# Moving a kernel's query and key loads to another queue, and splitting the work of its last tile in two halves

## The chip, the cores and the metric

The kernel runs on one core of one Trainium2 chip. The metric is the device time of one execution in microseconds (us), the median of several executions. The engines are TensorE (PE; PEld is its weight load), VectorE (DVE), ScalarE (ACT), GpSimd (POOL) and SyncE (SP), each with its own instruction queue; DMA transfers are issued from the queues of SP and GpSimd.

## The reference

One transformer layer over 2,048 tokens of 128 features, in fp32: attention with 16 heads and a feed-forward part, both with a layer norm before and after.

```python
x = x + _layernorm(attn(_layernorm(x)))
x = x + _layernorm(ffn(_layernorm(x)))

# attn: 16 heads, 8 content and 4 rotary dimensions a head
Q = concatenate([Qc, rope(Qr)]);  K = concatenate([Kc, rope(Kr)])
scores = clip(einsum('bhqd,bhkd->bhqk', Q, K), -80, 80)
weights = softmax(where(causal, scores, -inf) / sqrt(12))
attn = einsum('bhqk,bhkd->bhqd', weights, V).reshape(...) @ W_O

# ffn: hidden size 512, ternary weights with a scale per output
h = silu(tlin(x, w1)) * tlin(x, w2)
h = gelu(tlin(h, h1));  h = gelu(tlin(h, h2))
out = tlin(h, w3)
```

## The kernel before

The tokens are in four tiles of 512 (t = 0 to 3), a tile in four blocks of 128. The heads are in four groups of four, called quads. The program is written out by hand, one instruction stream for each engine, with semaphores between them.

**Projection** (to about 35 us). Queries and keys are computed and split in a high and a low part. SP stores quad zero's parts to DRAM (`store_q`, `store_k`), and they are loaded back in the layout that the scores want: `q_st` holds the queries of one quad for four tiles, `k_st` the keys. `load_q` is two DMAs, `load_k` four. Then SP stores the parts of quads one, two and three, 32 DMAs each (L414, L420), with a wait for each quad's landing (`rest_out`), and the feed-forward weights `w_all` after quad one's (L444 to L446).

**Attention** (about 35 to 305 us). Each quad is a list of steps (`STEPS`): for tile t all key blocks up to the diagonal. A step is the scores of four heads (L1074), the exponential from PSUM on ScalarE (L631), the clip on VectorE (L802, L811, L812; the softmax's own bounds are applied after the exponential), and the product with the values (L1095, `weigh`, three steps later). The quads run through a hardware loop, apart from the first and last steps (`quads`). While quad q runs, GpSimd issues the loads of quad q + 1 (L478 for queries, L486 for keys): a tile of queries or a group of keys may be overwritten once the last scores that read it are done. Between them it stages the values (`v_stage`, L491). TensorE waits for both loads ahead of a tile's first scores (L1057, L1059). VectorE also looks through `w_all` for low bits in some steps (`largest_lo`, L835), which decides between two forms of the feed-forward products.

**Feed-forward** (about 300 us to the end). A planned order of products (`FFN_PLAN`) pipelines one tile's last products with the next tile's first. `product` (L1175) adds for each of four blocks k the high and the low part of the activation; ScalarE writes a gelu twice (L683 `gf`, L684 `g2h`, the rounded high part), VectorE subtracts them to the low part (L960). The stage `down` ends the tile: ScalarE copies it with a scale to `y_sb` (L673; it lies in `attn`), TensorE turns it (`turn_output`, L979), VectorE takes statistics (`output_stats`: L695, L701, L704), GpSimd the power -1/2 (`inverse_root`, L472), and the result is centred, scaled and added to `x1`. For tiles zero to two GpSimd does these last three; for the last tile VectorE does them (L709, L972). SP then stores the tile (L451).

Of the kernel before, what the change touches and what calls it, by code (L numbers as in the profile page):

```python
# [23 lines left out]
F32 = mybir.dt.float32  # L24
F32R = mybir.dt.float32r
I32 = mybir.dt.int32
ALU = mybir.AluOpType
# [3 lines left out]
D = 128  # L31
# [110 lines left out]
def build(nc, x, wdown, wup, table, ident, mask, wo, w12, h12, w3, scales, out):  # L142
    with ExitStack() as ctx:
# [99 lines left out]


# [40 lines left out]
        q_in = [sem(f"q_in{t}") for t in range(NT)]  # L285
        v_in = sem("v_in")
# [35 lines left out]
        o_out = sem("o_out")  # L322

        block = ctx.enter_context(nc.Block())

# [65 lines left out]
        def _(sp):  # L391
# [41 lines left out]

            sp.wait_ge(k_in[NT - 1], 16 * 2 * PARTS)
            sp.wait_ge(q_in[NT - 1], 16 * 2)
            for quad in range(1, NQ):
# [6 lines left out]
                if quad == 1:  # L443
                    sp.dma_start(w12s, w12.rearrange("g p m -> p g m")).then_inc(ffnw_in, 16)  # L444
                    sp.dma_start(w3s, w3.rearrange("(k p) m -> p k m", p=128)).then_inc(ffnw_in, 16)
                    sp.dma_start(h12s, h12.rearrange("g (k p) m -> p g k m", p=128)).then_inc(ffnw_in, 16)  # L446

# [8 lines left out]
            sp.wait_ge(o_ready, NT + 1)  # L456
            store(NT - 1)
            sp.wait_ge(o_out, 16 * NT)
# [3 lines left out]
        def _(pool):  # L462
# [10 lines left out]

            def load_q(quad, t):

                for a in range(2):
                    src = q_dram[t][quad, :, :, 2 * a:2 * a + 2].rearrange("d i h n -> (d i) (h n)")
                    pool.dma_start(q_st[HALF * a:HALF * a + ROWS, t, :],  # L478
                                   src.unsqueeze(1).to_broadcast([DQK * PARTS, PARTS, 2 * TILE])).then_inc(q_in[t], 16)

            def load_k(quad, t):

                for a in range(2):
                    for j in range(PARTS):
                        src = k_dram[t][quad, j, :, 2 * a:2 * a + 2].rearrange("d h n -> d (h n)")
                        pool.dma_start(k_st[HALF * a + j:HALF * a + ROWS:PARTS, t, :],  # L486
                                       src.unsqueeze(1).to_broadcast([DQK, PARTS, 2 * TILE])).then_inc(k_in[t], 16)
# [16 lines left out]
            for t in range(NT):  # L504

                pool.wait_ge(parts_out[t], 16 * OUTS)
                load_k(0, t)
                load_q(0, t)
                first_quad_values(t)
# [6 lines left out]
            for q in range(NQ - 1):  # L516

                pool.wait_ge(rest_out, q * (16 * OUTS * NT) + 16 * OUTS * NT)
                for t in range(NT - 1):
                    pool.wait_ge(scores_done, q * (NHALF) + HALVES[LAST[t]])  # L520
                    load_q(q + 1, t)
                for c in range(NT):

                    pool.wait_ge(scores_done, q * (NHALF) + HALVES[KEYS_USED[c]])
                    load_k(q + 1, c)
# [757 lines left out]
```

## Time and profile before

| what | us |
|---|---|
| median of three executions | 416.0 |
| the three executions | 413.62, 416.06, 416.0 |
| the profiled execution | 413.62 |
| its span, first to last instruction | 411.5 |
| busy in it: TensorE / VectorE / ScalarE / GpSimd | 372.2 / 341.1 / 328.3 / 132.6 |
| mean granted TensorE clock, share of full | 0.972 |

Times inside the program are counted from the start of the span. Busy times leave out instructions that only wait, branch or issue a DMA for their own queue (SP's are shown as SPq). "Idle before" an instruction names what released it. Overlapping instructions of one engine can share a few hundredths of a microsecond, so a row that merges several is shorter than their sum.

### The profile page before, as it was taken

What the parts mean: (1) busy time and instruction counts of PE and PEld (TensorE: products, weight loads), DVE (VectorE), ACT (ScalarE), POOL (GpSimd) and SP (SyncE); (2) the same over time, 40 slices, a digit from 0 to 9 for tenths busy, and PEclk for the clock granted to TensorE, in tenths of its full rate; (3) what the DMA queues carried; (4) which work ended last, traced back from release to release, by engine and by line L of the source; (5) the groups of instructions that cost most, each with busy time, mean ns of one, the idle gap of its engine ahead of it and who ended that gap; (6) DMA issues with size and microseconds to landing.
All of it is one profiled execution on the core that took longest, in us unless ns stands there. A gap on an engine that the chain in (4) does not pass through costs nothing.

```text
span 411.5 us, 7863 instructions
## 1 busy us (share of the span) xinstructions
PE 372.2 (90%) x2554; PEld 174.6 (42%) x2554; DVE 341.1 (83%) x750; ACT 328.3 (80%) x397; POOL 132.6 (32%) x164
## 2 busy tenths in 40 slices
PE   3997999998999998999998999889889979999970
PEld 2763332322332232333232333323257857786750
DVE  5898988889988889988889988999767887869442
ACT  2368899999999999999999999989847646565550
POOL 4168223323710243610125500211132334536220
PEclk9997899999999999999999999999969999999995
DMA  5067396993620112320111210000000000000000
GB/s 160 29 167 202 104 282 189 263 281 118 183 60 0 38 48 67 89 64 0 38 38 46 69 38 2 0 2 2 2 2 2 0 0 2 25 0 25 2 25 25
DMA packets 18964, 27.67 MB, mean 67 GB/s; under 512 B 4436, under 2 KB 10196, under 8 KB 18932
## 3 DMA queue, kind: packets, MB, share of 16 engines
q0 software_dynamic: 7472, 15.48, 13.7%
q1 hardware_dynamic: 11468, 11.88, 9.9%
q8 instruction: 14, 0.23, 0.2%
q14 instruction: 10, 0.08, 0.1%
HBM read 20.00 MB, written 7.34 MB: 66 GB/s over the span
## 4 chain that ended last, share of the span: by engine, by line
PE 43%; issue 21%; ACT 21%; POOL 6%; DVE 5%; DMA 1%; ACTq 1%; SPq 0%; POOLq 0%
ACT p_sb L631 20%; PE ps L1095 18%; PE ps L1074 14%; PE ps L1175 6%; PE ps L979 3%; POOL g0l L560 2%; POOL rstd L472 2%; PE ps L1114 1%; DMA x_sb<-in_x 1%; POOL attn L532 1%; POOL attn L534 1%; DVE xn L709 1%; PE ps L1000 1%; PE ps L991 1%; DVE stat L695 1%
## 5 line engine op out<-in xcount | busy, mean ns | idle before, releaser
L631 ACT ACTIVATE p_sb<-ps 128x1024 f32<-128x1024 f32 x272 | 252.8, 1117 | 9.9 <-PE ps L1074 9.8
L1095 PE MATMUL ps<-p_sb,v_quad 128*9 128x512 f32 (+3 forms) x1280 | 145.2, 536 | 0.0
L802 DVE TENSOR_SCALAR p_sb<-p_sb 128x1024 f32<-128x1024 f32 x192 | 127.7, 694 | 13.7 <-ACT p_sb L631 12.8
L1074 PE MATMUL ps<-q_st,k_st 48*128 48x512 f32 (+3 forms) x640 | 114.5, 427 | 10.8 <-ACT p_sb L631 7.4
L1074 PEld LDWEIGHTS ps<-q_st,k_st 48*128 48x128 f32 x640 | 52.9, 185 | 113.4 <-ACT p_sb L631 102.5
L486 POOL DMA_DIRECT2D k_st<-k_parts x64 | 41.0, 653 | 42.4 <-PE ps L1074 34.7
L811 DVE SCALAR_TENSOR_TENSOR p_sb<-p_sb,msk 128x512 f32<-128x512 f32 (+1 forms) x80 | 46.6, 582 | 7.5 <-ACT p_sb L631 7.3
L472 POOL TENSOR_TENSOR rstd<-var_eps,neg_half 128x4 f32<-128x4 f32 x14 | 18.1, 1292 | 97.3 <-DVE var_eps L704 97.1
L683 ACT ACTIVATE gf<-ps,sc_sb 128x512 f32<-128x512 f32 x32 | 22.1, 690 | 32.5 <-PE ps L1175 32.3
L478 POOL DMA_DIRECT2D q_st<-q_parts x32 | 23.5, 767 | 58.6 <-PE ps L1074 44.0
L1095 PEld LDWEIGHTS ps<-p_sb,v_quad 128*9 128x9 f32 x1280 | 20.9, 89 | 46.7 <-issue 34.0
L812 DVE TENSOR_SCALAR p_sb<-p_sb 128x512 f32<-128x512 f32 (+1 forms) x80 | 38.4, 479 | 0.0
L560 POOL TENSOR_TENSOR g0l<-uf,g0h 128x512 fp32r<-128x512 f32 x16 | 22.5, 1408 | 23.2 <-DVE g0h L956 16.6
L1175 PE MATMUL ps<-g0h,w_hi 128*128 128x512 f32 x64 | 25.9, 405 | 3.6 <-POOL g0l L560 3.6
L1175 PE MATMUL ps<-g1h,w_hi 128*128 128x512 f32 x64 | 25.4, 397 | 1.1 <-DVE g1l L960 0.7
L1175 PE MATMUL ps<-g0l,w_hi 128*128 128x512 f32 x64 | 25.1, 392 | 0.0
L1175 PE MATMUL ps<-g1l,w_hi 128*128 128x512 f32 x64 | 25.0, 390 | 0.0
L960 DVE TENSOR_TENSOR g1l<-gf,g1h 128x512 fp32r<-128x512 f32 x16 | 11.1, 692 | 14.3 <-ACT g1h L684 14.2
L491 POOL TENSOR_TENSOR v_quad<-v_all,zeros 128x144 f32<-128x144 f32 x16 | 11.7, 732 | 31.8 <-PE ps L1095 31.7
L960 DVE TENSOR_TENSOR g2l<-gf,g2h 128x512 fp32r<-128x512 f32 x16 | 13.9, 891 | 4.4 <-ACT g2h L684 4.4
L1175 PE MATMUL ps<-xTh,w_hi 128*128 128x512 f32 (+1 forms) x32 | 14.7, 459 | 2.9 <-issue 2.7
L1175 PEld LDWEIGHTS ps<-g0h,w_hi 128*128 128x128 f32 x64 | 12.0, 188 | 8.0 <-POOL g0l L560 4.9
(112 smaller groups left out, 376.3 us busy)
## 6 DMA issues: line engine op xcount, KB each, us to landing
k_st<-k_parts POOLq DMA_DIRECT2D x64, 96.0 KB, 2.7
q_st<-q_parts POOLq DMA_DIRECT2D x32, 192.0 KB, 3.6
q_parts<-part SPq DMA_DIRECT2D x32, 64.0 KB
k_parts<-part SPq DMA_DIRECT2D x32, 64.0 KB
w_hi<-in_h POOLq DMA_DIRECT2D x1, 2048.0 KB, 14.2
w_all<-in_h SPq DMA_DIRECT2D x1, 2048.0 KB, 18.4
x_sb<-in_x SPq DMA_DIRECT2D x4, 256.0 KB, 4.0
q_parts<-part SPq DMA_DIRECT2D x32, 32.0 KB
```

Of the source, the lines that this page charges most:

```text
L472: pool.tensor_tensor(rstd[:, slot, :], var_eps[:, slot, :], neg_half[:, 0:NB], ALU.pow).then_inc(rstd_ready, 1)
L478: pool.dma_start(q_st[HALF * a:HALF * a + ROWS, t, :], src.unsqueeze(1).to_broadcast([DQK * PARTS, PARTS, 2 * TILE])).then_inc(q_in[t], 16)
L486: pool.dma_start(k_st[HALF * a + j:HALF * a + ROWS:PARTS, t, :], src.unsqueeze(1).to_broadcast([DQK, PARTS, 2 * TILE])).then_inc(k_in[t], 16)
L560: pool.tensor_tensor(g_l[0][:, m, :], u_f[m % 2][:], g_h[0][:, m, :].bitcast(F32), ALU.subtract).then_inc(u_low, 1)
L631: act.activation(p_sb[:, s % PBUF, 2 * half:2 * half + 2, :], ps[:, slot:slot + 2, :], ACT.Exp, scale=SCALE).then_inc(exp_done, 1)
L802: i = dve.tensor_scalar(p, p, LO, HI, ALU.max, ALU.min)
L811: dve.scalar_tensor_tensor(d, d, LO, cover, ALU.max, ALU.min)
L812: i = dve.tensor_scalar(r, r, LO, HI, ALU.max, ALU.min)
L960: dve.tensor_tensor(g_l[gen][:, m, :], g_f[gelu_buffer(pos)][:], g_h[gen][:, m, :].bitcast(F32), ALU.subtract).then_inc(g_low, 1)
L1074: i = pe.matmul(ps[:, 2 * slot + bank, first:first + TILE - c0], k_st[rows, kb // NB, key:key + 128], q_st[rows, t, hp * TILE + c0:(hp + 1 ...
L1095: i = pe.matmul(ps[32 * head:32 * head + VW, B_ACC + t % 2, c0:], v_quad[:, kb, head, :], p_sb[:, s % PBUF, 2 * unit + bank, first:first + ...
L1175: i = pe.matmul(ps[:, bank, :], wh, v, start=(n == 0), stop=(n == last))
```

## The change

In words: the loads of quads one to three (`load_q`, `load_k`) are issued by SP, in the same order as before, after the stores of that quad; since SP's queue is one, the stores of quad two now come after the loads of quad one. GpSimd keeps quad zero's loads and the staging of values. The loads of quads one to three count on semaphores of their own (`q_next`, `k_next`), which start at 1, and TensorE waits for these in addition to the old ones. The destination is addressed as fp32.

The last tile's end is done in halves of 256 tokens: the product `down` in two PSUM banks with the high halves of the last block ahead of its low halves (`down_last`), the copy in two instructions, the transposes in two pairs (`turn_last`), statistics and power for two blocks at a time. VectorE then centres four blocks without the power, and scales and adds in one instruction for each block. Two stores of 128 KB take the place of one of 256 KB.

```diff
         B_FLAG, B_XT, B_YT = 7, 6, 7
+        TAIL_DOWN, TAIL_T = (4, 5), (7, 6)
...
+        k_next = [sem(f"k_next{t}") for t in range(NT)]
+        q_next = [sem(f"q_next{t}") for t in range(NT)]
...
+        def load_q(eng, quad, t):
+            for a in range(2):
+                src = q_dram[t][quad, :, :, 2 * a:2 * a + 2].rearrange("d i h n -> (d i) (h n)")
+                eng.dma_start(q_st[HALF * a:HALF * a + ROWS, t, :].bitcast(F32),
+                              src.unsqueeze(1).to_broadcast([DQK * PARTS, PARTS, 2 * TILE])).then_inc(q_in[t] if quad == 0 else q_next[t], 16)
+        def load_k(eng, quad, t):
+            for a in range(2):
+                for j in range(PARTS):
+                    src = k_dram[t][quad, j, :, 2 * a:2 * a + 2].rearrange("d h n -> d (h n)")
+                    eng.dma_start(k_st[HALF * a + j:HALF * a + ROWS:PARTS, t, :].bitcast(F32),
+                                  src.unsqueeze(1).to_broadcast([DQK, PARTS, 2 * TILE])).then_inc(k_in[t] if quad == 0 else k_next[t], 16)
...
+            for t in range(NT):
+                sp.sem_inc(q_next[t], 1)
+                sp.sem_inc(k_next[t], 1)
             sp.wait_ge(k_in[NT - 1], 16 * 2 * PARTS)
             sp.wait_ge(q_in[NT - 1], 16 * 2)
             for quad in range(1, NQ):
@@ -444,6 +475,14 @@
                     sp.dma_start(w12s, w12.rearrange("g p m -> p g m")).then_inc(ffnw_in, 16)
                     sp.dma_start(w3s, w3.rearrange("(k p) m -> p k m", p=128)).then_inc(ffnw_in, 16)
                     sp.dma_start(h12s, h12.rearrange("g (k p) m -> p g k m", p=128)).then_inc(ffnw_in, 16)
+                for t in range(NT - 1):
+                    sp.wait_ge(scores_done, (quad - 1) * NHALF + HALVES[LAST[t]])
+                    load_q(sp, quad, t)
+                for c in range(NT):
+                    sp.wait_ge(scores_done, (quad - 1) * NHALF + HALVES[KEYS_USED[c]])
+                    load_k(sp, quad, c)
+                load_q(sp, quad, NT - 1)
...
             with sp.Fori(0, NT - 1) as t:
                 sp.wait_ge(o_ready, t + 2)
                 store(t)
-            sp.wait_ge(o_ready, NT + 1)
-            store(NT - 1)
-            sp.wait_ge(o_out, 16 * NT)
+            for half in range(2):
+                blocks = slice(NB * (NT - 1) + 2 * half, NB * (NT - 1) + 2 * half + 2)
+                sp.wait_ge(tail_ready, half + 1)
+                sp.dma_start(out_t[:, blocks, :], x1[:, blocks, :]).then_inc(o_out, 16)
+            sp.wait_ge(o_out, 16 * (NT + 1))
...
             for t in range(NT):
                 pool.wait_ge(parts_out[t], 16 * OUTS)
-                load_k(0, t)
-                load_q(0, t)
+                load_k(pool, 0, t)
+                load_q(pool, 0, t)
                 first_quad_values(t)
             pool.wait_ge(scores_done, HALVES[LAST[1]])
@@ -514,18 +540,9 @@
             pool.dma_start(h12h, h12.rearrange("g (k p) m -> p g k m", p=128)).then_inc(ffnw_hi, 16)
             for q in range(NQ - 1):
-                pool.wait_ge(rest_out, q * (16 * OUTS * NT) + 16 * OUTS * NT)
-                for t in range(NT - 1):
-                    pool.wait_ge(scores_done, q * (NHALF) + HALVES[LAST[t]])
-                    load_q(q + 1, t)
                 for c in range(NT):
-                    pool.wait_ge(scores_done, q * (NHALF) + HALVES[KEYS_USED[c]])
-                    load_k(q + 1, c)
                     pool.wait_ge(pv_done, q * NSTEP + KEYS_USED[c])
                     v_stage(q + 1, c).then_inc(v_in, 1)
-                load_q(q + 1, NT - 1)
...
             ffn_tiles(pool, gpsimd_segment)
-            inverse_root(4 * NT - 1, 0)
+            for half in range(2):
+                blocks = slice(2 * half, 2 * half + 2)
+                pool.wait_ge(tail_var, half + 1)
+                pool.tensor_tensor(rstd[:, 0, blocks], var_eps[:, 0, blocks], neg_half[:, blocks], ALU.pow).then_inc(tail_rstd, 1)
...
+                    if stage == "down" and kind == "last":
+                        act.wait_ge(yT_done, NT - 1)
+                        for half in range(2):
+                            cols = slice(half * TILE // 2, (half + 1) * TILE // 2)
+                            act.wait_ge(tail_mm, half + 1)
+                            act.activation(y_sb[:, cols], ps[:, TAIL_DOWN[half], 0:TILE // 2], ACT.Copy, scale=sc_sb[:, 4 * MB:4 * MB + 1]).then_inc(tail_y, 1)
                         continue
                     act.wait_ge(ff_mm, done("mm", t, kind, prev, pos))
...
             ffn_tiles(dve, vector_segment)
-            output_stats(NT - 1)
-            last = slice(NB * (NT - 1), NB * NT)
-            apply_x(lambda n: o_y[:, n, :], lambda n: ps[:, B_YT, n * D:(n + 1) * D], 4 * NT - 1, 0).then_inc(ln_mul, 1)
-            dve.wait_ge(ln_mul, NT)
-            dve.tensor_tensor(x1[:, last, :], x1[:, last, :], o_y, ALU.add).then_inc(o_ready, 1)
+            dve.wait_ge(o_ready, NT)
+            for half in range(2):
+                blocks = range(2 * half, 2 * half + 2)
+                dve.wait_ge(tail_T, half + 1)
+                for n in blocks:
+                    i = dve.bn_stats(stat[:, 0, n, :], ps[:, TAIL_T[half], (n % 2) * D:(n % 2 + 1) * D])
+                i.then_inc(tail_stats, 1)
+                dve.wait_ge(tail_stats, half + 1)
+                for n in blocks:
+                    i = dve.bn_aggr(mv[:, 0, n, :], stat[:, 0, n, :])
+                i.then_inc(tail_mv, 1)
+                dve.wait_ge(tail_mv, half + 1)
+                dve.tensor_scalar(var_eps[:, 0, 2 * half:2 * half + 2], mv[:, 0, 2 * half:2 * half + 2, 1], EPS, None, ALU.add).then_inc(tail_var, 1)
+            for n in range(NB):
+                i = dve.tensor_scalar(o_y[:, n, :], ps[:, TAIL_T[n // 2], (n % 2) * D:(n % 2 + 1) * D], mv[:, 0, n, 0:1], None, ALU.subtract)
+            i.then_inc(tail_centred, 1)
+            dve.wait_ge(tail_centred, 1)
+            for half in range(2):
+                dve.wait_ge(tail_rstd, half + 1)
+                for n in range(2 * half, 2 * half + 2):
+                    x1_rows = x1[:, NB * (NT - 1) + n, :]
+                    i = dve.scalar_tensor_tensor(x1_rows, o_y[:, n, :], rstd[:, 0, n:n + 1], x1_rows, ALU.mult, ALU.add)
+                i.then_inc(tail_ready, 1)
...
                 if nth == 0 and half == 0:
-                    pe.wait_ge(q_in[t], (q + 1) * (16 * 2))
-                if nth == 0 and half == 0:
-                    pe.wait_ge(k_in[t], (q + 1) * (16 * 2 * PARTS))
+                    pe.wait_ge(q_in[t], 16 * 2)
+                    pe.wait_ge(k_in[t], 16 * 2 * PARTS)
+                    if not isinstance(q, int) or q > 0:
+                        pe.wait_ge(q_next[t], q * (16 * 2) + 1)
+                        pe.wait_ge(k_next[t], q * (16 * 2 * PARTS) + 1)
...
             def turn_output(t):
-                last = isinstance(t, int) and t == NT - 1
-                pe.wait_ge(ff_act, base("act", t) + TOTAL["last" if last else "mid", "act"])
+                pe.wait_ge(ff_act, base("act", t) + TOTAL["mid", "act"])
                 pe.wait_ge(mv_done, t + 3 * NT)
                 transpose4(B_YT, lambda n: y_sb[:, n * 128:(n + 1) * 128]).then_inc(yT_done, 1)
+            def down_last(terms, with_lo):
+                def add(k, low, half, start, stop):
+                    _, w, wh, ah, al = terms[k]
+                    v = (al if low else ah)[:, half * TILE // 2:(half + 1) * TILE // 2]
+                    dst = ps[:, TAIL_DOWN[half], 0:TILE // 2]
+                    if with_lo:
+                        return pe.matmul(dst, w, v.bitcast(F32), start=start, stop=stop)
+                    return pe.matmul(dst, wh, v, start=start, stop=stop)
+                h2 = [p for p, (s, _, _) in enumerate(FFN_PLAN) if s == "h2"]
+                for k in range(MB - 1):
+                    pe.wait_ge(*terms[k][0])
+                    for low in (False, True):
+                        for half in range(2):
+                            add(k, low, half, k == 0 and not low, False)
+                pe.wait_ge(ff_act, done("act", NT - 1, "last", "mid", h2[MB - 1]))
+                for half in range(2):
+                    add(MB - 1, False, half, False, False)
+                pe.wait_ge(*terms[MB - 1][0])
+                for half in range(2):
+                    add(MB - 1, True, half, False, True).then_inc(tail_mm, 1)
+            def turn_last():
+                pe.wait_ge(mv_done, 4 * NT - 1)
+                for half in range(2):
+                    pe.wait_ge(tail_y, half + 1)
+                    for n in range(2 * half, 2 * half + 2):
+                        i = pe.transpose(ps[:, TAIL_T[half], (n % 2) * 128:(n % 2 + 1) * 128], y_sb[:, n * 128:(n + 1) * 128], id_sb[:])
+                    i.then_inc(tail_T, 1)
...
+                        if stage == "down" and kind == "last":
+                            down_last(terms, with_lo)
+                            continue
                         product(bank, terms, with_lo)
...
             with pe.If(flag[0] != 0):
                 ffn_tiles(pe, tensor_segment(True))
-                turn_output(NT - 1)
+                turn_last()
             with pe.Else():
                 ffn_tiles(pe, tensor_segment(False))
-                turn_output(NT - 1)
+                turn_last()
```

SP's queue between the stores of quad one and those of quad two, before (`q_parts` and `k_parts` are the DRAM copies, `w_all` the weights):

```order
L414 DMA q_parts<-part 4x4x512
L420 DMA k_parts<-part 16x512
L444 DMA w_all<-in_w 128x2x512
L445 DMA w_all<-in_w 128x4x128
L446 DMA w_all<-in_h 128x8x512
L414 DMA q_parts<-part 8x4x512
L420 DMA k_parts<-part 32x512
L414 DMA q_parts<-part 4x4x512
L420 DMA k_parts<-part 16x512
L414 DMA q_parts<-part 8x4x512
```

And now:

```order
L442 DMA q_parts<-part 4x4x512
L448 DMA k_parts<-part 16x512
L475 DMA w_all<-in_w 128x2x512
L476 DMA w_all<-in_w 128x4x128
L477 DMA w_all<-in_h 128x8x512
L343 DMA q_st<-q_parts 48x1x1024 x6
L351 DMA k_st<-k_parts 24x1x1024 x16
L343 DMA q_st<-q_parts 48x1x1024 x2
L442 DMA q_parts<-part 8x4x512
L448 DMA k_parts<-part 32x512
L442 DMA q_parts<-part 4x4x512
L448 DMA k_parts<-part 16x512
```

The 24 loads of a quad stand between the weights and the next quad's stores; the stores of quads two and three each begin behind such a block.

TensorE's queue at the end of the program, the last tile's stage `down` and the transposes, before (`g2h`, `g2l` are the high and low parts of the last hidden activation, `w_hi` the weights, `attn` here is `y_sb`):

```order
L1175 MATMUL ps<-g2h,w_hi 128x512 [waits g_low,ff_act]
L1175 MATMUL ps<-g2l,w_hi 128x512
L1175 MATMUL ps<-g2h,w_hi 128x512 [waits g_low]
L1175 MATMUL ps<-g2l,w_hi 128x512
L1175 MATMUL ps<-g2h,w_hi 128x512 [waits g_low]
L1175 MATMUL ps<-g2l,w_hi 128x512
L1175 MATMUL ps<-g2h,w_hi 128x512 [waits g_low]
L1175 MATMUL ps<-g2l,w_hi 128x512
L979 MATMUL ps<-id_sb,attn 128x128 [waits mv_done,ff_act]
L979 MATMUL ps<-id_sb,attn 128x128 x3
```

And now:

```order
L1249 MATMUL ps<-g2h,w_hi 128x256 [waits g_low]
L1249 MATMUL ps<-g2h,w_hi 128x256
L1249 MATMUL ps<-g2l,w_hi 128x256 x2
L1249 MATMUL ps<-g2h,w_hi 128x256 [waits ff_act]
L1249 MATMUL ps<-g2h,w_hi 128x256
L1249 MATMUL ps<-g2l,w_hi 128x256 [waits g_low]
L1249 MATMUL ps<-g2l,w_hi 128x256
L1270 MATMUL ps<-id_sb,attn 128x128 [waits tail_y,mv_done]
L1270 MATMUL ps<-id_sb,attn 128x128
L1270 MATMUL ps<-id_sb,attn 128x128 [waits tail_y]
L1270 MATMUL ps<-id_sb,attn 128x128
```

Eight products of 512 columns became sixteen of 256, and the last block's high halves have a wait apart from that of the low ones.

VectorE's queue behind its last low part, before:

```order
L695 BN_STATS stat<-ps 128x6 [waits o_ready,yT_done]
L695 BN_STATS stat<-ps 128x6 x3
L701 BN_AGGR mv<-stat 128x2 [waits stats_done]
L701 BN_AGGR mv<-stat 128x2 x3
L704 TENSOR_SCALAR var_eps<-mv 128x4 [waits mv_done]
L709 TENSOR_SCALAR attn<-ps,mv,rstd 128x128 [waits rstd_ready]
L709 TENSOR_SCALAR attn<-ps,mv,rstd 128x128 x3
L972 TENSOR_TENSOR x<-x,attn 128x512 [waits ln_mul]
```

And now, from the statistics of the second half on (those of the first stand just ahead and read the same):

```order
L1001 BN_STATS stat<-ps 128x6 [waits tail_T]
L1001 BN_STATS stat<-ps 128x6
L1005 BN_AGGR mv<-stat 128x2 [waits tail_stats]
L1005 BN_AGGR mv<-stat 128x2
L1008 TENSOR_SCALAR var_eps<-mv 128x2 [waits tail_mv]
L1010 TENSOR_SCALAR attn<-ps,mv 128x128 x4
L1017 SCALAR_TENSOR_TENSOR x<-attn,rstd,x 128x128 [waits tail_rstd,tail_centred]
L1017 SCALAR_TENSOR_TENSOR x<-attn,rstd,x 128x128
L1017 SCALAR_TENSOR_TENSOR x<-attn,rstd,x 128x128 [waits tail_rstd]
L1017 SCALAR_TENSOR_TENSOR x<-attn,rstd,x 128x128
```

The apply of two operands and the add of a whole tile became a subtraction and a scaled add per block, and statistics stand twice.

## Rows read from the trace of the kernel before

**Rows 1.** Busy time by stretch: us, engines busy (instructions), clock, DMA share, GB/s

```profile
core 0: us, PE busy (x) PEld busy (x) DVE busy (x) ACT busy (x) POOL busy (x), PEclk, DMA share, GB/s
45.00:112.00 67.00, 65.21 (x524) 21.09 (x522) 60.29 (x114) 65.88 (x72) 23.65 (x33) 1.00 0.74 204
...
176.00:240.00 64.00, 62.21 (x502) 20.16 (x500) 58.00 (x109) 62.98 (x69) 17.79 (x26) 1.00 0.15 43
```

**Rows 2.** The chain that ended last, attention: start us, us, what

```profile
52.56 1.69 ACT p_sb L631 x2
...
116.43 1.70 ACT p_sb L631 x2
...
180.21 0.89 ACT p_sb L631
```

**Rows 3.** GpSimd's timeline: start us, us, engine, line, operation, count, idle before

```profile
104.46 2.94 POOL L486 DMA_DIRECT2D k_st<-k_parts  x4
...
143.47 2.33 POOL L486 DMA_DIRECT2D k_st<-k_parts  x4 [7.74 <-PE ps L1074]
```

**Rows 4.** SP's queue in the timeline, quad zero's time

```profile
69.26 0.51 SPq L446 DMA_DIRECT2D w_all<-in_h  x1
...
88.92 0.45 SPq L420 DMA_DIRECT2D k_parts<-part  x1
```

**Rows 5.** DMA issues by group: what, count, KB each, us to landing

```profile
k_st<-k_parts POOLq DMA_DIRECT2D x64, 96.0 KB, 2.7
q_st<-q_parts POOLq DMA_DIRECT2D x32, 192.0 KB, 3.6
...
out<-x SPq DMA_DIRECT2D x4, 256.0 KB, 2.3
```

**Rows 6.** VectorE's timeline in attention

```profile
87.75 0.41 DVE L835 TENSOR_SCALAR lo_bits<-w_all 128x470 int32 x1 [0.40 <-DMA w_all<-in_h]
...
144.40 1.31 DVE L802 TENSOR_SCALAR p_sb<-p_sb 128x1024 f32<-128x1024 f32 x2
```

**Rows 7.** TensorE's weight loads at the start of quad two's scores

```profile
161.53 0.19 PEld L1074 LDWEIGHTS ps<-q_st,k_st 48*128 48x128 f32 x2 [1.28 <-ACT p_sb L631]
```

**Rows 8.** The timeline of the tail, all engines

```profile
396.02 0.39 PE L1175 MATMUL ps<-g2h,w_hi 128*128 128x512 f32 x1
...
396.25 0.39 PE L1175 MATMUL ps<-g2l,w_hi 128*128 128x512 f32 x1
...
397.52 0.69 DVE L960 TENSOR_TENSOR g2l<-gf,g2h 128x512 fp32r<-128x512 f32 x1 [1.12 <-ACT g2h L684]
...
398.27 0.50 PE L1175 MATMUL ps<-g2h,w_hi 128*128 128x512 f32 x1 [0.72 <-DVE g2l L960]
...
399.04 0.69 ACT L673 ACTIVATE attn<-ps,sc_sb 128x512 f32<-128x512 f32 x1 [1.55 <-PE ps L1175]
...
399.78 0.66 PE L979 MATMUL ps<-id_sb,attn 128*128 128x128 f32 x4 [0.78 <-ACT attn L673]
400.47 0.89 DVE L695 BATCH_NORM_STATS2 stat<-ps 128x6 f32<-128x128 f32 x4 [2.26 <-PE ps L979]
401.40 0.38 DVE L701 BATCH_NORM_AGGREGATE mv<-stat 128x2 f32<-128x6 f32 x4
...
402.06 1.02 POOL L472 TENSOR_TENSOR rstd<-var_eps,neg_half 128x4 f32<-128x4 f32 x1 [8.74 <-DVE var_eps L704]
403.12 1.37 DVE L709 TENSOR_SCALAR attn<-ps,mv,rstd 128x128 f32<-128x128 f32 x4 [1.13 <-POOL rstd L472]
404.52 0.69 DVE L972 TENSOR_TENSOR x<-x,attn 128x512 f32<-128x512 f32 x1
```

**Rows 9.** Costliest groups of the page; then VectorE in the feed-forward timeline

```profile
L631 ACT ACTIVATE p_sb<-ps 128x1024 f32<-128x1024 f32 x272 | 252.8, 1117 | 9.9 <-PE ps L1074 9.8
...
L472 POOL TENSOR_TENSOR rstd<-var_eps,neg_half 128x4 f32<-128x4 f32 x14 | 18.1, 1292 | 97.3 <-DVE var_eps L704 97.1
...
326.81 1.13 DVE L868 SCALAR_TENSOR_TENSOR x<-ps,rstd,x_sb 128x128 f32<-128x128 f32 x4 [0.31 <-POOL rstd L472]
```

More of the change, by code:

```diff
@@ L322, in build @@
         o_out = sem("o_out")
-        block = ctx.enter_context(nc.Block())
+        tail_mm = sem("tail_mm")
+        tail_y = sem("tail_y")
+        tail_T = sem("tail_T")
+        tail_stats = sem("tail_stats")
+        tail_mv = sem("tail_mv")
+        tail_var = sem("tail_var")
+        tail_rstd = sem("tail_rstd")
+        tail_centred = sem("tail_centred")
+        tail_ready = sem("tail_ready")
+        block = ctx.enter_context(nc.Block())
+        def load_q(eng, quad, t):
[9 more added lines that the diff above has]
+                                  src.unsqueeze(1).to_broadcast([DQK, PARTS, 2 * TILE])).then_inc(k_in[t] if quad == 0 else k_next[t], 16)
         OUTS = 4 * PARTS
@@ L472, in inverse_root @@
                 pool.tensor_tensor(rstd[:, slot, :], var_eps[:, slot, :], neg_half[:, 0:NB], ALU.pow).then_inc(rstd_ready, 1)
[L474 to L487, printed above, removed]
             def v_stage(quad, c):
@@ L1224, in segment @@
                                       g_h[2][:, k, :], g_l[2][:, k, :]) for k in range(MB)]
+                        if stage == "down" and kind == "last":
+                            down_last(terms, with_lo)
+                            continue
                         product(bank, terms, with_lo)
```

## The prediction, made before the changed kernel was run

> **What bounds the kernel now.** I read the busy time by stretch first [rows 1]. In the first and in the third of the quads that run in a loop ScalarE is busy for 65.88 of 67 us and 62.98 of 64 us, TensorE for 97% as well, VectorE for some 90%, GpSimd for 28 to 35%. So attention goes at the pace of the exponentials with TensorE close behind, and the two queues that this change rearranges (GpSimd's and SP's) are the idle ones. The question for the first edit is therefore only whether a load lands late, or whether its issue costs one of the three busy engines something.
>
> Then the chain that ended last [rows 2]: the same exponential of three successive quads starts at 52.56, 116.43 and 180.21. The first period is 63.87 us, the second 63.78. In the first of the stretches of rows 1 the DMA engines were busy for 0.74 of the time (204 GB/s), in the other for 0.15 (43 GB/s), and the page's slices put nearly all of that traffic before 112 us. A quad that carries the heavy traffic is 0.09 us longer than the next: the pace of attention hardly feels DMA.
>
> Last the tail [rows 8]. From the last low part g2l (397.52 + 0.69 = 398.21) everything is one chain with no overlap: two last products, one copy of 0.69, four transposes 0.66, statistics 0.89, aggregation 0.38, the add of epsilon with its two steps 0.28 (401.78 to 402.06), the power on GpSimd 1.02, four centrings 1.37, an add 0.69. It ends at 405.21. The store behind it needs 2.3 to land [rows 5]. The span is 411.5, the execution took 413.62, that is 2.1 around the span, which I take as unchanged. The other two runs took 416.00 and 416.06, so the profiled run is the lowest of three and 2.4 below the median of 416.0.
>
> **Part one: the loads go from GpSimd's queue to SP's.** Moved are, for each of three quads, 16 key loads and 8 query loads, 72 in all. Does any come late? SP's stores of quads two and three now stand behind the loads of the quad before. For the loop's middle case: SP issues the last key group at about 104.5, as GpSimd did [rows 3]; 6 issues of half a microsecond take it to about 108. The 32 stores of quad two took from 69.8, behind the weights, to 89.37, 19.6 us [rows 4], so they end near 127; landing adds some 5. The first two query loads of the next quad then go out near 132, some 20 us later than now. The next quad's scores start at 161.53 [rows 7]. The key loads wait for the scores as before (143.47 [rows 3]), and 143.47 + 2.33 + 2.7 to land [rows 5] is 148.5: 13 us early. The query loads land near 137, 24 us early. For quad one the first loads go out behind the weights of the feed-forward part on the same queue: issued near 70, needed near 161.53 - 63.8 = 97.7. If they wait for those weights to have landed they land after 87.75 plus a few us, still early. So no wait of TensorE for a load is added: 0. Quad zero's loads stay on GpSimd's queue; that they no longer change the type at the destination is counted 0, since the chain has no load in it [rows 2].
>
> Does the issue's going off GpSimd free VectorE? While GpSimd issued four key loads from 143.47 to 145.80 [rows 3], two clips of VectorE took 1.31 us from 144.40 on [rows 6], 0.03 more than two of the 0.69 us pieces with their overlap take elsewhere (1.28). Taken as real for all 72 that is 0.03 x 36 pairs = 1 us of VectorE, which has slack; counted 0, bounds 0 and 1 us gained.
>
> TensorE gets two more waits at each tile's first scores: 4 tiles x 3 quads x 2 = 24. The trace has no pair with and without; the nearest is the step from one VectorE instruction to the next that waits for it, 401.36 to 401.40 [rows 8], 0.04. All exposed it is 24 x 0.04 = 1.0 us lost; hidden behind the exponentials it is 0. ScalarE's idle share of 1.6% [rows 1] says nearly hidden: I take 0.1, and keep 0 to 1.0.
>
> The FFN weights: VectorE waits 0.40 at 87.75 for w_all, issued at 69.26 [rows 4, 6]. Behind it stood the 32 stores of quad two; now six query loads follow it instead and the stores go later. At best the 0.40 goes, and by the 0.09 between periods it is worth no more than 0.1. I count 0.
>
> **Part two: the tail in halves.** The starting point is unchanged, g2l of the third block ready at 398.21.
> - Products. TensorE begins the final product at 396.02, a 512-column product every 0.23 (396.02, 396.25 [rows 8]). Half the columns: half of 0.23 is 0.12; from the other side, the four transposes of 128 columns took 0.66 with the last one's 0.27 in it, so 0.13 each. So 12 half products take 1.4 to 1.6 and end near 397.6; before, six ended their issue at 397.4. The two high halves of the last block now go before g2l is ready instead of behind it. At 398.27 only the low halves are left: the first ends near 398.27 + 0.28 = 398.55, the second 0.12 later. Before, the pair ended at 399.0. If the halves cost 0.19 each, between half and whole, twelve end at 398.3 and the first low half at 398.95: gain 0.05 to 0.45, taken 0.45.
> - Copy. 512 columns took 0.69. The exponential of 1,024 takes 1.12 [rows 9], so 512 columns are worth 0.43 and 256 are 0.21: a half costs 0.48. First half ready at 398.59 + 0.48 = 399.07, second at about 399.5.
> - Transposes. Four in 0.66, two in about 0.41: first pair done at 399.12 + 0.41 = 399.53, second at 399.95, before VectorE asks for it. Statistics start at 399.56 instead of 400.47: 0.91 earlier (0.45 if products and copy gain the least).
> - VectorE, per half: two statistics 0.48 (four 0.89), two aggregations 0.23 (four 0.38), the add some 0.2 (0.28 less the step to GpSimd), small steps between: 0.95. Two halves 1.9: at 401.45. Before, one pass cost 1.5 (400.47 to about 402.0). The split costs 0.4 here.
> - Power. GpSimd takes 1.02 for four columns [rows 8]; the mean of the line is 1.29 [rows 9]. Two in a row from 400.5 end at 402.6 to 403.1. VectorE meanwhile centres, four pieces from PSUM, at 401.5 to 402.9: 1.37 as the old apply (four of 0.40 overlapped). So the 1.1 us in which VectorE waited for the power (to 403.12) is filled.
> - Scale and add. Four of a scalar_tensor_tensor with 128 columns took 1.13 [rows 9]: first half ready at 403.5, second at 404.1. Before, 405.21. The first half needs the first power (by 401.8 at the latest), the second half the second power (by 403.1, wanted at 403.5): no wait.
>
> Net 1.1 us. The Trainium skill, VectorE: DVE Perf Modes, section on the trn2 errata, says that instructions reading SBUF pay a fixed latency each, so that small tiles pay it per tile, and asks for 512 elements or more; that rule speaks against this edit, which replaces one 512-wide add by four 128-wide instructions. The rows agree that there is such a fixed part (0.69 for one of 512, 1.13 for four of 128), and the sum above already carries it; by the page's formula for fp32, an estimate, four would take 4 x 0.29 = 1.16.
>
> - Store. Two of 128 KB replace one of 256 KB. The first is issued at 403.5 and takes SP 0.4, so the second is free to go at 404.1. Landing is 2.3 for the whole tile [rows 5]; a key load of 96 KB took 2.7, so a smaller transfer need not land sooner. I take 0.1 gained, between 0 and half of the 0.4 that its issue takes SP.
>
> Sum: 1.1 (tail) + 0.1 (store) - 0.1 (waits) = 1.1 us gained. On its own scale 413.62 - 1.1 = 412.5; from the median 416.0 - 1.1 = 414.9. I forecast 414.9 us. Tail bounds: products, copy and statistics at the worst ends give 0.3; at the best (centring from PSUM as short as 1.13, store 0.2) 1.5.
>
> **The rivals.**
> - A, attention gains too. If issuing a load from GpSimd held VectorE or the DMA engines up, 72 fewer would give time back. The Trainium skill, SBUF — State Buffer, section SBUF: two separate sides, has GpSimd and VectorE's fast mode lock each other out of a shared port while GpSimd writes descriptors, and SP's queue free of that. For it: VectorE has 48 clips a quad, all SBUF to SBUF. Against: the clips beside the issues are not longer than 0.03 [rows 6], and the period is the same with 204 as with 43 GB/s. Price: up to 1 us from the 36 pairs, plus 0.1 of w_all, so 413.8; a chance of 0.12.
> - B, the tail's gain is eaten: the second power decides. If each takes 1.5 and the first half's starts late, or the halved products run at the full weight load, VectorE finishes near 404.9 and the gain is 0.3: 415.7, no change. For it: the power's spread, 1.02 here and 1.29 in the mean. Against: 0.4 of margin at the mean. 0.20.
> - C, slower: w_all lands later. The six query loads of quad one (192 KB each [rows 5], 1.15 MB) now share SP's queue with the weights (11 blocks of 128 x 512 floats, 2.75 MB) for which VectorE already waits in quad zero. If the queue serves them evenly instead of in order, the weights land up to 1.15 MB / 204 GB/s = 5.6 us later [rows 1, 4]. VectorE's clips stand behind that wait, then TensorE's products and the exponentials. It costs one for one beyond the few clips of cushion, some 2 us; it makes the kernel slower from 1.1 + 2 = 3.1 us of delay on, and ends at 414.9 + 3.6 = 418.5 at worst. Against: the same 1.15 MB was in flight then on GpSimd's queue, and the 32 stores with their small packets leave that stretch. 0.06.
> - D, waits exposed: all 24 cost 0.04 and the tail gives only 0.5: 416.5, slightly slower than before. It decides from 1.1 us of exposed waits on. Against: ScalarE is at 98%. 0.04.
>
> **How the numbers follow.** Forecast 0.58, A 0.12, B 0.20, C 0.06, D 0.04. One percent is 4.2 us, about what a measurement of this kernel can tell from no change. No priced case gains that much by itself; but the three runs lie 2.4 apart and the median may fall at the low level (412.5 - 1 = 411.5 with A), so faster by over 1% gets 0.08; slower needs C in full, 0.04; the rest, 0.88, is within 1%. The range reaches down to the low level with the tail's best, 413.62 - 1.5 - 0.3 = 411.8, and up to D with a little spread, 416.8; C is left out.
>
> **What would show it.** Right: the quad period stays 63.8; GpSimd's row of the slices is nearly empty in attention; no wait of TensorE for k_st or q_st; SP's 32 stores of quad two start near 108; statistics in the last tile start near 0.9 earlier after g2l than before (1.35 instead of 2.26), the end of the last x1 write 5.9 after g2l's end instead of 7.0. Wrong: a period off by over 0.3; VectorE waiting longer than 0.4 for w_all (C); a wait for the power before the last scale and add (B); half products over 0.15 apart.

## The result, and the profile after

| what | us |
|---|---|
| median, changed kernel | 409.81 |
| median, kernel before, beside it | 415.59 |
| ratio, with its 95% interval | 0.9854 (0.9832 to 0.9877) |
| profiled execution / its span | 412.89 / 411.0 |

The change makes the kernel 1.5% faster, some 6 us. I had forecast 1.1 us and a range down to 411.8 us; the median lies below it. To a gain of over 1% I had given a chance of 0.08. The ratio compares fast executions alone: three of the changed kernel's twenty were slow, one of them with 448.5 us, and one of the kernel before took 670.8.

The profiled execution is 3 us longer than the median, so its span of 411.0 says little. It holds a stretch at a granted TensorE clock of 0.50 near 100 us, seen below. What compares well is a stretch without such a slip: the one from the end of VectorE's last low part g2l to the end of the span. Before, that was 411.5 - 398.21 = 13.3 us [rows 8]. Here is the same stretch of the changed kernel, from its timeline (start us, us, engine, line, operation, what its engine had waited for):

```profile
401.93 0.40 PE L1249 MATMUL ps<-g2l,w_hi 128*128 128x256 f32 x2
...
402.24 0.69 DVE L988 TENSOR_TENSOR g2l<-gf,g2h 128x512 fp32r<-128x512 f32 x1 [1.12 <-ACT g2h L712]
402.26 0.51 PE L1249 MATMUL ps<-g2h,w_hi 128*128 128x256 f32 x2
...
402.98 0.50 PE L1249 MATMUL ps<-g2l,w_hi 128*128 128x256 f32 x2 [0.22 <-DVE g2l L988]
403.47 0.84 ACT L687 ACTIVATE attn<-ps,sc_sb 128x256 f32<-128x256 f32 x2 [1.26 <-PE ps L1249]
...
404.08 0.71 PE L1270 MATMUL ps<-id_sb,attn 128*128 128x128 f32 x4 [0.60 <-ACT attn L687]
404.60 0.50 DVE L1001 BATCH_NORM_STATS2 stat<-ps 128x6 f32<-128x128 f32 x2 [1.67 <-PE ps L1270]
...
405.66 0.71 POOL L585 TENSOR_TENSOR rstd<-var_eps,neg_half 128x2 f32<-128x2 f32 x1 [7.63 <-DVE var_eps L1008]
...
406.37 1.12 DVE L1010 TENSOR_SCALAR attn<-ps,mv 128x128 f32<-128x128 f32 x4
406.54 0.70 POOL L585 TENSOR_TENSOR rstd<-var_eps,neg_half 128x2 f32<-128x2 f32 x1 [0.17 <-DVE var_eps L1008]
407.53 1.14 DVE L1017 SCALAR_TENSOR_TENSOR x<-attn,rstd,x 128x128 f32<-128x128 f32 x4
408.17 0.92 SPq L498 DMA_DIRECT2D out<-x  x2
```

From 402.24 + 0.69 = 402.93 to 411.0 are 8.0 us: 5.25 fewer. Of these VectorE's last write accounts for 1.3 (5.74 behind g2l instead of 7.0) and the store's landing for 0.4. Where the rest went is in lines that I had not read. They are the closing instructions of each queue. The trace gives them line 143, the `with` that encloses the kernel's whole body; none of them is written out in it. Before (PEldq is TensorE's queue):

```profile
L143 PEldq DRAIN  x1: 698/698/698, 399.8 to 399.8; - x1
L143 POOLq DRAIN  x1: 9232/9232/9232, 402.0 to 402.0; - x1
L143 DVEq DRAIN  x1: 730/730/730, 404.5 to 404.5; - x1
L143 SPq COMPARE_BRANCH  x1: 38/38/38, 407.6 to 407.6; - x1
L143 SPq DRAIN  x1: 13/13/13, 407.7 to 407.7; - x1
L143 SPq EVENT_SEMAPHORE  x1: 17/17/17, 411.4 to 411.4; - x1
```

And in the changed kernel:

```profile
L143 POOLq DRAIN  x1: 3032/3032/3032, 406.5 to 406.5; - x1
L143 DVEq DRAIN  x1: 1174/1174/1174, 407.5 to 407.5; - x1
L143 SPq COMPARE_BRANCH  x1: 38/38/38, 410.6 to 410.6; - x1
L143 SPq DRAIN  x1: 13/13/13, 410.7 to 410.7; - x1
L143 SPq EVENT_SEMAPHORE  x1: 17/17/17, 410.9 to 410.9; - x1
```

The columns are the shortest, median and longest duration in ns and the start in us. Each queue ends with a DRAIN. VectorE's and GpSimd's begin while the engine's last instruction still runs and are over behind it (VectorE's DRAIN ends at 405.26, its last write at 405.21). All queues then meet at a semaphore (EVENT_SEMAPHORE). Before, the last store had landed and SP stood at the meeting point at 407.7; GpSimd's DRAIN started with its last power at 402.0 and lasted 9.23 us, to 411.26. The kernel's end was GpSimd's. In the changed kernel the DRAIN lasts 3.03 us and ends at 409.54, ahead of SP's 410.7: the end is the store's. The last power runs beneath the start of the DRAIN, so the part behind it is 8.18 us before (from 403.08) and 2.30 after (from 407.24). GpSimd had issued 99 DMAs before (64 key loads, 32 query loads and three of weights) and 27 after.

SP's waits in the last microseconds say the same. Before:

```profile
SPq L143 <- PEq L143: 3.7, 1, 3.7
SPq L143 <- DMA out<-x: 1.9, 1, 1.9
```

After:

```profile
SPq L143 <- DMA out<-x: 1.5, 1, 1.5
SPq L143 <- PEq L143: 0.2, 1, 0.2
```

The 3.7 us at the meeting point are gone. They are booked to TensorE's queue, whose DRAIN had ended at 400.5; the queue that came last was GpSimd's.

The loads came early enough, as worked out. SP's queue in the changed kernel:

```profile
71.48 4.83 SPq L343 DMA_DIRECT2D q_st<-q_parts  x6
80.48 23.33 SPq L351 DMA_DIRECT2D k_st<-k_parts  x16
103.86 1.54 SPq L343 DMA_DIRECT2D q_st<-q_parts  x2
105.45 0.65 SPq L442 DMA_DIRECT2D q_parts<-part  x1
...
123.32 0.44 SPq L448 DMA_DIRECT2D k_parts<-part  x1
125.03 14.29 SPq L343 DMA_DIRECT2D q_st<-q_parts  x6
```

The stores of quad two start at 105.45 behind quad one's last load, the next query loads at 125.03 (near 108 and 132 in the prediction), and no row of TensorE's waits names a load of quads one to three. The feed-forward weights `w_all` land in 9.5 us instead of 18.4 and VectorE no longer waits for them. The pace of attention is the same. In the changed kernel two long runs of exponentials begin at

```profile
116.92 51.44 ACT L651 ACTIVATE p_sb<-ps 128x1024 f32<-128x1024 f32 x56 [0.33 <-PE ps L1123]
...
180.71 51.44 ACT L651 ACTIVATE p_sb<-ps 128x1024 f32<-128x1024 f32 x56 [0.33 <-PE ps L1123]
```

63.79 us apart, against 63.78 before [rows 2]. The quad ahead took 66.85 here. It holds 6.6 us at a granted clock of 0.50 instead of 1.00 (the third column from the right of the windows view of the changed kernel):

```profile
99.90:106.50 6.60, 6.60 (x34) 1.98 (x38) 5.15 (x11) 3.93 (x5) 0.00 (x0) 0.50 0.45 135
```

The kernel before with its last power left out (below) shows the same slip at the same place, 0.50 from 100.2 to 106.8, and a quad of 66.83, so it does not take the change to bring it about.

### The profile page after: what moved, and what is told of

It is laid out like the page before. It is cut to its first block and busy times, and to the rows that moved or that the text cites. A ratio compares the mean times of both kernels' runs of the same rounds, so it can differ in the third digit from the quotient of the medians.

```text
span 411.0 us, 7908 instructions
## 1 busy us (share of the span) xinstructions
PE 376.9 (92%) x2562; PEld 177.0 (43%) x2562; DVE 342.1 (83%) x754; ACT 328.7 (80%) x398; POOL 82.4 (20%) x93
## 5 line engine op out<-in xcount | busy, mean ns | idle before, releaser
L1144 PE MATMUL ps<-p_sb,v_quad 128*9 128x512 f32 (+3 forms) x1280 | 147.1, 543 | 0.0
L1123 PE MATMUL ps<-q_st,k_st 48*128 48x512 f32 (+3 forms) x640 | 115.7, 431 | 11.1 <-ACT p_sb L651 7.8
L1123 PEld LDWEIGHTS ps<-q_st,k_st 48*128 48x128 f32 x640 | 53.9, 189 | 115.3 <-ACT p_sb L651 104.2
L839 DVE SCALAR_TENSOR_TENSOR p_sb<-p_sb,msk 128x512 f32<-128x512 f32 (+1 forms) x80 | 47.7, 596 | 8.5 <-ACT p_sb L651 8.2
L517 POOL TENSOR_TENSOR v_quad<-v_all,zeros 128x144 f32<-128x144 f32 x16 | 10.4, 655 | 174.0 <-PE ps L1144 174.0
L513 POOL TENSOR_TENSOR rstd<-var_eps,neg_half 128x4 f32<-128x4 f32 x13 | 17.1, 1315 | 94.2 <-DVE var_eps L732 94.0
L604 ACT ACTIVATE part<-ps 128x512 fp32r<-128x512 f32 x12 | 7.2, 597 | 10.8 <-PE ps L1046 10.3
L1224 PEld LDWEIGHTS ps<-g1h,w_hi 128*128 128x128 f32 x64 | 12.0, 188 | 5.3 <-DVE uf L979 1.2
```

What stands on the lines that cost most here:

```text
L513: pool.tensor_tensor(rstd[:, slot, :], var_eps[:, slot, :], neg_half[:, 0:NB], ALU.pow).then_inc(rstd_ready, 1)
L517: return pool.tensor_tensor(v_quad[:, NB * c:NB * (c + 1), :, :].rearrange("p k h v -> p k (h v)"), v_all[:, NB * c:NB * (c + 1), bass.ds( ...
L839: dve.scalar_tensor_tensor(d, d, LO, cover, ALU.max, ALU.min)
L1123: i = pe.matmul(ps[:, 2 * slot + bank, first:first + TILE - c0], k_st[rows, kb // NB, key:key + 128], q_st[rows, t, hp * TILE + c0:(hp + 1 ...
L1144: i = pe.matmul(ps[32 * head:32 * head + VW, B_ACC + t % 2, c0:], v_quad[:, kb, head, :], p_sb[:, s % PBUF, 2 * unit + bank, first:first + ...
L1224: i = pe.matmul(ps[:, bank, :], wh, v, start=(n == 0), stop=(n == last))
```

## The experiments

The theory from here on: the kernel ends when the later of two is through, the last store's landing or GpSimd's closing DRAIN, and the DRAIN's length follows the number of DMAs that GpSimd has issued in the whole program. The rivals: the halves of the tail carry the gain, or attention runs faster without GpSimd's issues.

**Part one alone (e1_loads), and once more (e8_loads_again).** The changes for the loads without those of the tail:

```diff
+                for t in range(NT - 1):
+                    sp.wait_ge(scores_done, (quad - 1) * NHALF + HALVES[LAST[t]])
+                    load_q(sp, quad, t)
...
-                    load_k(q + 1, c)
```

> The kernel before with part one alone: SP issues the loads of quads one to three, the tail is the old one. Theory (the end waits for GpSimd's closing drain, which lasts some 0.082 us for each DMA that GpSimd has issued: 9.23 us with 99, 3.03 us with 27, less the power that runs beneath): GpSimd's last work ends, 27 x 0.082 = 2.3 us later its drain ends, and the store's landing is last; the span behind the last g2l falls from 13.3 to about 9.7, the kernel is 3.5 us faster (ratio 0.991). Rival one (the gain is the tail's alone): no change, ratio 1.000. Rival two (attention is faster without GpSimd's issues): the gain of some 5 us shows in the stretch before the tail and the quad period falls under 63.7.

Measured: ratio 0.9878 (0.9846 to 0.9911). Of the closing lines of its trace:

```profile
L143 POOLq DRAIN  x1: 3355/3355/3355, 401.3 to 401.3; - x1
L143 SPq COMPARE_BRANCH  x1: 38/38/38, 406.8 to 406.8; - x1
```

The tail's own rows are the old ones (VectorE's last write 6.99 behind g2l), the DRAIN is 2.30 behind the power, and the span ends 9.74 behind g2l, 3.54 sooner than before. That is what the theory gave for the end (about 9.7, 3.5 sooner), and the first rival falls: the tail cannot carry the whole gain. The quad periods are 63.78 and 63.79, with one of 65.32 between them, and none is under 63.7, so the second falls in the form that I gave it. But the interval, read in us, is 3.7 to 6.4, and 3.54 lies just outside. So it was run again.

> Part one alone once more, on the same chip and beside the same runs of before. Theory: 3.54 us faster, ratio 0.9915. Rival (something ahead of the tail too): 5 us, 0.988 again.

Measured: ratio 0.9877 (0.9832 to 0.9921), the span again 9.74 behind g2l, periods 63.79 and 63.79. This interval holds 0.9915 as well as 0.988. Taken together, as if they were independent, the two runs give 0.9878 with an upper end near 0.990 (an estimate from the two intervals), and 0.9915 is outside: the theory accounts for the end and not for all of the time that part one gained.

**Part two alone (e2_tail).** The changes for the tail, with all loads on GpSimd:

```diff
-            inverse_root(4 * NT - 1, 0)
+            for half in range(2):
+                blocks = slice(2 * half, 2 * half + 2)
+                pool.wait_ge(tail_var, half + 1)
...
```

> The kernel before with part two alone: the tail in halves, GpSimd issues all loads. Theory (drain): VectorE's chain is 1.3 us shorter, but the end waits for GpSimd, whose last power ends 0.56 us earlier behind g2l than before and which then drains for 8.2 us: 0.5 us faster (ratio 0.999). Rival one (the tail's halves carry the gain): over 4 us faster, ratio 0.988. As I predicted the tail's own share: 1.2 us, ratio 0.997.

Measured: ratio 0.9969 (0.9939 to 0.9999).

```profile
L143 POOLq DRAIN  x1: 8910/8910/8910, 401.2 to 401.2; - x1
L143 SPq COMPARE_BRANCH  x1: 38/38/38, 405.2 to 405.2; - x1
...
SPq L143 <- PEq L143: 4.9, 1, 4.9
```

VectorE's last write is 5.74 behind g2l as in the changed kernel and SP is ready 1.7 sooner than before, yet it then waits 4.9 instead of 3.7. The span ends 12.73 behind g2l: 0.55 sooner, which is what GpSimd's last power gained. Most of the tail's 1.7 us of shorter chain pay only once the DRAIN is out of the way. 0.55 + 3.54 is 4.1, and both together give 5.25: the two parts need each other.

**Small DMAs put back on GpSimd (e3_tiny72, e5_tiny36, e6_tiny12).** In the changed kernel, six (three, one) DMAs of 4 bytes behind each staging of values, in attention and over 150 us before the end:

```diff
+                    for i in range(6):
+                        n = 6 * (NT * q + c) + i
+                        pool.dma_start(idle[0:1, n:n + 1], ident[0:1, n:n + 1]).then_inc(idle_in, 16)
...
+            pool.wait_ge(idle_in, 16 * 72)
```

> The changed kernel, with 72 more DMAs of 4 bytes each on GpSimd's queue, six behind each staging of values in attention, into a tile that nothing reads. Theory, if the drain counts DMAs: 99 again, it lasts 8.2 us behind the last power, which ends 4.3 behind g2l, so the end is 4.7 us later than the changed kernel's: about 0.6 us faster than before (ratio 0.998). If it counts descriptors or bytes, these 72 add little: the drain stays near 2.5 and the kernel is 5.5 us faster than before. Rival two (load issues slow attention): the tiny ones cost VectorE or TensorE their time in attention, the tail stays at 8.1.

Measured: ratio 0.9977 (0.9946 to 1.0008). The DRAIN is back:

```profile
L143 POOLq DRAIN  x1: 8906/8906/8906, 401.7 to 401.7; - x1
L143 SPq COMPARE_BRANCH  x1: 38/38/38, 405.8 to 405.8; - x1
```

8.17 us behind the last power, the same as with 99 DMAs of which 72 were loads of 96 and 192 KB. So it is the count, not bytes: 288 bytes in all cost what 9 MB did. Nor is it the packets of GpSimd's DMA queue (packets, MB, share), first of the kernel before, then of this one:

```profile
q0 software_dynamic: 7472, 15.48, 13.7%
q0 software_dynamic: 5552, 6.04, 5.4%
```

Nor do GpSimd's other instructions show in it: e2_tail and e7_loads_tiny72 have 200 and 196 recorded instructions on that queue, with 99 DMAs each, and the DRAINs are 8.18 and 8.17. Attention's periods stay at 63.80 and 63.79.

> The changed kernel with 36 more DMAs of 4 bytes on GpSimd's queue, three behind each staging, so 63 in all. Theory: each DMA that GpSimd has issued adds 0.0817 us to its closing drain ((8.18 - 2.30) / 72), so the drain ends 63 x 0.0817 + 0.09 = 5.24 us behind the last power, that is 4.31 + 5.24 = 9.55 behind the last g2l; with the 0.24 of the closing handshake the span ends 9.8 behind it, 1.8 later than in the changed kernel (8.03). Rival (a threshold, as where the number outgrows a ring): 2.3 or 8.2, nothing between.

> The changed kernel with 12 more such DMAs, 39 in all. Theory: the drain lasts 39 x 0.0817 + 0.09 = 3.28 us behind the last power and ends 7.6 behind g2l, SP is ready for the end at 7.80: the end is still the store's, 8.03 behind g2l, as in the changed kernel. Rival (each DMA on GpSimd's queue costs its 0.08 at the end in any case): 9.0.

Each of these two was executed once (411.72 and 412.11 us, beside 413.54 of the kernel before), and the comparison goes by the traces:

| DMAs issued by GpSimd | DRAIN behind the last power | end of span behind g2l |
|---|---|---|
| 27 (changed kernel) | 2.30 | 8.03 |
| 39 (e6_tiny12) | 3.27 | 8.02 |
| 63 (e5_tiny36) | 5.23 | 9.78 |
| 99 (e3_tiny72) | 8.17 | 12.72 |

```profile
L143 POOLq DRAIN  x1: 4007/4007/4007, 405.7 to 405.7; - x1
L143 POOLq DRAIN  x1: 5967/5967/5967, 403.6 to 403.6; - x1
```

are the rows of 39 and of 63. The four lie on one line to 0.01 us, 0.0816 us a DMA, with no step. With 39 the end is still the store's: twelve of these DMAs cost nothing, since SP is ready 1.2 us behind the DRAIN's end in the changed kernel and still 0.2 us behind it in e6_tiny12.

**The DRAIN begun sooner (e4_no_root).** This kernel leaves out the last tile's power and scales that tile by the root of the tile before:

```diff
-            inverse_root(4 * NT - 1, 0)
...
-            apply_x(lambda n: o_y[:, n, :], lambda n: ps[:, B_YT, n * D:(n + 1) * D], 4 * NT - 1, 0).then_inc(ln_mul, 1)
+            apply_x(lambda n: o_y[:, n, :], lambda n: ps[:, B_YT, n * D:(n + 1) * D], 4 * NT - 2, 0).then_inc(ln_mul, 1)
```

> The kernel before, without the last tile's power: the last tile is scaled by the previous tile's root, which lies in the same place. So GpSimd's last work is the add of tile two, 8 us before the old end of its work. Theory: the drain of 8.2 us begins there and is over by the time the last store lands; the end is the store's: 3.6 us for the drain and 1.1 us for the power off VectorE's chain, 4.7 us faster (ratio 0.989). Rival (the drain's length is fixed by something that happens at the end, or it is not what the end waits for): only the 1.1 us of the power go, ratio 0.997.

Measured: ratio 0.9851 (0.9817 to 0.9886).

```profile
396.80 1.30 POOL L536 TENSOR_TENSOR x<-x,attn 128x512 f32<-128x512 f32 x1
...
L143 POOLq DRAIN  x1: 9517/9517/9517, 396.8 to 396.8; - x1
L143 SPq COMPARE_BRANCH  x1: 38/38/38, 411.1 to 411.1; - x1
```

With all 99 DMAs on GpSimd the DRAIN is as long as ever, 8.18 us behind the last work, but it starts at 396.8 with the add of tile two and is over at 406.3, while the last tile is still being finished. The span ends 8.50 behind g2l, 4.78 sooner than before (4.7 expected): 1.24 on VectorE's chain, 3.54 at the meeting point. So the cost is not the DRAIN but its place behind GpSimd's last instruction.

**Part one with the count kept (e7_loads_tiny72).** Part one alone and the 72 small DMAs on top: GpSimd issues 99 DMAs as before, and the real loads go through SP.

> Part one alone, and 72 DMAs of 4 bytes put on GpSimd's queue where the loads were: the real loads go through SP, the count on GpSimd's queue is 99 as before. Theory (the count at the end is all that part one changes): no difference to the kernel before, ratio 1.000, the span ends 13.3 behind the last g2l. Rival (moving the loads also frees something ahead of the tail, for which the 1.2% of part one alone leaves room beyond the 3.54 us seen behind g2l): ratio 0.996 to 0.998 with the tail at 13.3.

Measured: ratio 0.9973 (0.9936 to 1.0009), the span 13.27 behind g2l.

```profile
L143 POOLq DRAIN  x1: 9227/9227/9227, 406.6 to 406.6; - x1
```

The stretch behind g2l is the old one to 0.01 us. The ratio does not separate the two expectations; a gain of up to 0.6% ahead of the tail is not excluded, and none is shown.

## Why the prediction was wrong

**The end.** The step that failed is the paragraph on the tail: it ended the chain at 405.21, gave the store 2.3 us to land, set the span of 411.5 beside it and went on. 405.24 plus 2.3 is 407.5, and the last 3.9 us of the span stood unexplained. The sum passed over them as over something that stays, like the 2.1 us outside the span. They were GpSimd's DRAIN (3.5) and the meeting behind it, and the DRAIN depended on exactly what part one moves. The sum needed a line "who is last at the end": GpSimd, by 3.5 us.

**Part one, counted 0.** What it asked held: no load came late, no undisturbed quad changed its period, the 24 more waits of TensorE and the end of VectorE's wait for the weights make no difference that shows in 63.79. But a term of 3.54 us stood outside the question and was put at nothing. Of rival A, in which fewer issues on GpSimd give time back, the direction was right and the place and the size were not: the price was up to 1 us in attention, and it was 3.54 us at the end. Rival A was weighed by a rule of the Trainium skill, SBUF — State Buffer, section SBUF: two separate sides: GpSimd and VectorE in a fast mode lock each other out of a port that they share. The periods with and without the loads on GpSimd (63.80 in part two alone, 63.79 in part one alone) show no effect of it here.

**Part two.** The mechanism held, the sizes were off in both directions. VectorE's last write came 5.74 behind g2l (5.9 said). In it:

- Statistics start 1.67 behind g2l, 1.35 said. The low half's product ends later: ScalarE's copy starts 0.49 behind the product's start where I had 0.32. Twelve half products followed each other every 0.12, as worked out, and a pair of them takes 0.40. But a pair behind a wait takes 0.50 (402.98 above): the first product after a pause lasts 0.10 longer. [Rows 8] had it, 0.50 at 398.27 behind a wait beside 0.39 at 396.02, and I gave the halves the time of an unbroken stream. The other 0.15 are 0.08 each in the copy (0.61 from its start to the first transpose, 0.53 said) and in the transposes (0.52 to the statistics, 0.44 said).
- From the first statistics to the centring passed 1.77 instead of 1.94.
- The centring took 1.12 instead of 1.37, and each power 0.70 for two columns where I kept 1.02. VectorE never waited for a power, and rival B did not come about.
- The two stores: SP was ready 2.06 behind VectorE's last write instead of 2.51, the 128 KB landing in 1.9 against 2.3 [rows 5]. I had taken 0.1 for this and it was 0.4.

Together 1.7 us where 1.2 was said; but by itself, with the old count on GpSimd, part two brought 0.55 in the span. The tail's gain was real on VectorE and was not the kernel's until the DRAIN was gone. Neither rival for the worse (C, D) has a trace in the runs.

**What the sum is now.** Before: the end is the DRAIN's, 4.86 (last power behind g2l) + 8.18 + 0.24 (the meeting) = 13.28. After: the store's, 5.74 + 2.06 + 0.23 = 8.03. Part one alone: the store's, 9.51 + 0.23 = 9.74. Part two alone: the DRAIN's, 4.31 + 8.18 + 0.24 = 12.73. Outside the span 1.95 us are left with the new tail (12 executions each of e2_tail and e3_tiny72) and 2.12 with the old (before), which adds some 0.2. The changed kernel's 5.25 + 0.2 = 5.4 us is a ratio of 0.987 and lies within the interval.

**What stays open.** The middle values of all ratios lie 0.1 to 0.4% under what the spans behind g2l give. With the real loads on SP it is 0.06 (e3_tiny72) to 0.38% (e8_loads_again), with all loads on GpSimd 0.14 (e2_tail) and 0.34% (e4_no_root), so no tie to the loads' queue is shown. The executions of the kernel before spread over more than 4 us, and the slow quads fall in different places (the 66.85 of the changed kernel is the quad ahead of the one with 65.32 in e1_loads). Whether something ahead of the tail gives up to 1.6 us or the comparison does is not settled. Why the DRAIN takes 0.08 us for each DMA, though the last of them had landed over 150 us before, the runs do not show.

## What to carry to other kernels

Read the last microseconds of a span queue by queue, down to the closing instructions: the end belongs to the queue that is ready last, and that may be one with nothing left to compute. Where GpSimd has issued many DMAs (0.08 us each here), either its last instruction should come early enough for its closing DRAIN to run beside other work, or the DMAs should go through SP. An edit that shortens one chain to the end is priced only once it is known that this chain is the last.

## What the runs showed of the hardware

- GpSimd's closing DRAIN grows by 0.0816 us for each DMA that it issued anywhere in the program: 2.30 us with 27, 3.27 with 39, 5.23 with 63, 8.18 with 99, whether these are of 4 bytes or of 192 KB. 72 DMAs moved to SP's queue added nothing to SP's DRAIN (0.013 us before and after).
- The first product behind a wait lasted 0.10 us longer than one in a stream at the same granted clock (1.00): 0.50 against 0.39 with 512 columns, a pair of 0.50 against 0.40 with 256. The product behind it began 0.34 after it instead of 0.23 (512 columns).
- The power on GpSimd took 0.70 for two columns and 1.02 for four in the same place.
